# Denominators and numerators issued ahead of the q stack, the reciprocal one slot later

**Trace summary.** How to read it: one execution, slowest core, us unless ns; L and a number is a source line. 1 busy time by engine, 2 the same in 40 slices (tenths; PEclk the granted TensorE clock), 3 DMA queues, 4 the chain that set the end, 5 groups by cost and what they waited for, 6 DMA issues and landing times. The chain is left out here.

```text
span 1222.9 us, 25814 instructions
## 1 busy us (share of the span) xinstructions
PE 873.3 (71%) x7455; PEld 446.6 (37%) x7456; DVE 720.6 (59%) x1753; ACT 596.3 (49%) x1355; POOL 532.5 (44%) x690
## 2 busy tenths in 40 slices
PE   3567777866868668786686967879229999999900
PEld 1223333433334333343333433422115666666600
DVE  1665566866766667666676766852234545555555
ACT  1125644645555455554655645656014455555537
POOL 3103323653534434344344552555424555555661
PEclk9958888988988887787988888987559999999955
DMA  4434346355362553625536355212266222222295
GB/s 97 94 60 105 78 93 135 84 132 117 78 140 71 127 117 77 142 67 122 123 87 138 76 128 124 65 57 52 60 183 182 69 73 72 74 73 71 63 246 167
DMA packets 141403, 125.91 MB, mean 103 GB/s; under 512 B 24299, under 2 KB 127213, under 8 KB 138240
## 3 DMA queue, kind: packets, MB, share of 16 engines
q1 hardware_dynamic: 132864, 107.74, 37.5%
q0 software_dynamic: 8448, 16.93, 4.2%
HBM read 67.51 MB, written 56.83 MB: 102 GB/s over the span
## 5 line engine op out<-in xcount | busy, mean ns | idle before, releaser
L722 ACT ACTIVATE probs<-score 128x512 f32<-128x512 f32 x640 | 363.2, 598 | 352.4 <-PE score L536 348.6
L859 DVE TENSOR_REDUCE part_max<-maxs 128x8 f32<-128x1024 f32 x320 | 388.2, 1219 | 168.7 <-PE maxs L588 165.1
L468 POOL TENSOR_SCALAR_AFFINE_SELECT probs<-probs 128x512 f32<-128x512 f32 (+1 forms) x320 | 174.8, 547 | 422.4 <-ACT probs L722 419.6
L561 PE MATMUL maxs<-k_stack,q_stack 48*128 48x512 bf16 (+3 forms) x1024 | 227.0, 327 | 142.3 <-DVE part_max L859 110.3
L536 PE MATMUL score<-q_stack,k_stack 51*128 51x512 bf16 (+3 forms) x1024 | 256.5, 321 | 19.8 <-ACT probs L722 10.2
L613 PE MATMUL attn<-probs,v_aug 128*32 128x512 f32 (+3 forms) x2048 | 223.0, 512 | 4.5 <-DVE heads_out L873 2.8
L561 PEld LDWEIGHTS maxs<-k_stack,q_stack 48*128 48x128 bf16 x1024 | 73.5, 98 | 317.8 <-DVE part_max L859 155.2
L1119 POOL DMA_INDIRECT expert_results<-res,res_to x136 | 133.6, 982 | 125.1 <-DVE res_to L1248 86.1
L586 PE MATMUL maxs<-ahead,rows_of 64*128 64x256 bf16 (+1 forms) x640 | 160.3, 270 | 0.0
L486 POOL DMA_INDIRECT expert_rows<-image,row_i x128 | 127.7, 998 | 44.1 <-issue 29.2
L1155 PE MATMUL psH<-probs,rowsT 128*128 x272 | 142.7, 607 | 5.0 <-ACT rowsT L1199 4.6
(11 more groups left out here) (152 smaller groups left out, 1070.5 us busy)
## 6 DMA issues: line engine op xcount, KB each, us to landing
parts_q<-q_parts SPq DMA_DIRECT2D x96, 128.0 KB, 2.4
parts_k<-k_parts SPq DMA_DIRECT2D x96, 128.0 KB, 3.0
q_stack<-parts_q SPq DMA_DIRECT2D x32, 384.0 KB
k_stack<-parts_k SPq DMA_DIRECT2D x32, 384.0 KB
rows<-expert_rows SPq DMA_DIRECT2D x136, 65.0 KB
ya<-expert_results SPq DMA_DIRECT2D x32, 256.0 KB, 5.3
heads<-heads_out SPq DMA_DIRECT2D x64, 72.0 KB
x_in<-_attn_hidden_states_dram SPq DMA_DIRECT2D x16, 256.0 KB, 3.1
```

What stands on the lines that cost most here:

```text
L468: pool.affine_select(out=blocks, in_=blocks, compare_op=ALU.is_ge, fill=0.0, base=0, pattern=pattern, channel_multiplier=-1).then_inc(s_tr ...
L561: pe.matmul(bank[:, c0:c0 + P * (i + 1)], qs[lo:lo + MAX_ROW, HP * g + pr, P * i:P * i + P], ks[lo:lo + MAX_ROW, HP * g + pr, 0:P * (i + 1 ...
L722: act.activation(probs[:, g % 2, k, :], score[:, k % 2], ACT.Exp).then_inc(s_exp, 1)
L859: dve.tensor_reduce(part_max[:, kind, :, at:at + 4], maxs[:, (g * MB + m) % 2].rearrange("p c (i t) -> p c i t", t=P), AX.X, ALU.max)\
```

**Timings so far.**

| | before |
|---|---|
| median of 3 runs | 1224.52 us (1222.8 to 1232.02) |
| the profiled execution | 1224.68 us, span 1222.9 us |
| busy | PE 873.3 us (71%), DVE 720.6 (59%), ACT 596.3 (49%), POOL 532.5 (44%) |
| reciprocals (L888) | 16, 553 ns each, first at 156.8, last at 872.1 us |
| VectorE idle before them | 93.2 us in all 16 |
| denominators and numerators, issue to landing | 5.2 and 5.3 us in the window 380 to 440 us |
| rden_all, issue to landing | 3.3 us, median of 16 |
| one batch in the trace | window 390.40 to 435.60 us: PE busy 33.95, DVE 31.95 |
| DMA share, 400 to 407 and 407 to 414 us | 1.01 and 0.71 |
| granted TensorE clock, the same two and 414 to 435 us | 0.75, 0.52 and 1.00 |

**Computes.**

```python
logits = jnp.einsum('bthl,bsl->bhts', q_lat, latent_k) / math.sqrt(l)
logits = jnp.where(causal[None, None], logits, jnp.float32(-1e+30))
attn = jax.nn.softmax(logits, axis=-1)
ctx_lat = jnp.einsum('bhts,bsl->bhtl', attn, latent_v)
heads = jnp.einsum('bhtl,hld->bthd', ctx_lat, v_up)
out = heads.reshape(b, t, h * d) @ Wout.T
x = _layernorm(x + out)
```

**Change tried.** The loads of denominators and numerators get a semaphore each, and are issued ahead of the first half of the stack loads for b+2 instead of after it. VectorE waits for the denominators alone, GpSimd for the numerators. The reciprocal stands at slot (2, 0), after that slot's reduction and the ranking step, where it stood at (1, 4) (or (2, 2) in steps without a batch of their own).

```diff
--- before.py
+++ after.py
@@ -256,7 +256,8 @@
         s_pv = sem("quad_attended")
         s_oc = sem("quad_copied")
         s_hd = sems("heads_stored", STACK)
-        s_nd = sems("numer_denom_loaded", STACK)
+        s_den = sems("denom_loaded", STACK)
+        s_num = sems("numer_loaded", STACK)
         s_rd = sem("recip_made")
         s_rst = sems("recip_stored", STACK)
         s_rl = sems("recip_loaded", STACK)
@@ -364,15 +365,14 @@
                     dst = heads_dram[prev.buf].rearrange("(g q) r t -> q r g t", q=QUAD)
                     for q in range(QUAD):
                         sp.dma_start(dst[q], heads_out[CT * q:CT * q + D + 1]).then_inc(s_hd[prev.buf], 16)
-                if far.exists:
-                    load_stack(far, 0)
                 if prev.exists:
                     sp.wait_ge(s_hd[prev.buf], QUAD * 16 * (prev.round + 1))
                     wait(sp, s_ht, prev.num)
                     sp.dma_start(denom[:], heads_dram[prev.buf][:, D, :].rearrange("h (c t) -> h c t", c=D))\
-                      .then_inc(s_nd[prev.buf], 16)
-                    sp.dma_start(numer[:], heads_dram[prev.buf][:, 0:D, :]).then_inc(s_nd[prev.buf], 16)
+                      .then_inc(s_den[prev.buf], 16)
+                    sp.dma_start(numer[:], heads_dram[prev.buf][:, 0:D, :]).then_inc(s_num[prev.buf], 16)
                 if far.exists:
+                    load_stack(far, 0)
                     if prev.exists:
                         store_parts(far, 1)
                     load_stack(far, 1)
@@ -499,7 +499,7 @@
                         if (g, v) == ((2, 4) if b.exists else (3, 2)) and prev.exists:
 
                             wait_apart(pool, s_rl[prev.buf], 16 * (prev.round + 1), s_passed_pool)
-                            wait_apart(pool, s_nd[prev.buf], 2 * 16 * (prev.round + 1), s_passed_pool)
+                            wait_apart(pool, s_num[prev.buf], 16 * (prev.round + 1), s_passed_pool)
                             wait_apart(pool, s_op, prev.num, s_passed_pool)
                             pool.tensor_tensor(headsT[:], numer[:], rden_all[:], ALU.mult).then_inc(s_ht, 1)
 
@@ -882,9 +882,9 @@
                             rank(done)
                         if (g, m) == (2, 1) and done.exists:
                             place(done)
-                        if (g, m) == ((1, 4) if b.exists else (2, 2)) and prev.exists:
-
-                            dve.wait_ge(s_nd[prev.buf], 2 * 16 * (prev.round + 1))
+                        if (g, m) == (2, 0) and prev.exists:
+
+                            dve.wait_ge(s_den[prev.buf], 16 * (prev.round + 1))
                             dve.reciprocal(rden[:], denom[:]).then_inc(s_rd, 1)
                         if (g, m) == (0, 2) and done.exists:
```

**Outcome.** Change in run time: +4.2%.

The changed kernel takes 1279.42 us, median of four runs (1273.06 to 1287.42), against 1224.2 us before (four runs too): a ratio of 1.0421, 95% interval 1.0373 to 1.0470. It is 4.2% slower. The profiled execution took 1287.42 us, its span is 1285.6 us.

What follows compares the result with a forecast made beforehand. No engine was taken as the limit; VectorE stands at the reciprocal until numerators land. Gains of 1.0 us for each of 13 batches and about 1.5 for each of three last, 17 of 1224.5, gave 1208 us, 8 in 10 between 1186 and 1231.

Steps and rivals of the forecast that it cites:

- The stall at the reciprocal would mostly go: VectorE at the reciprocal: denominators land about when it comes to them, so most of the 6 us a batch goes.
- Most of that gain would be stopped by the k stack: SyncE's queue is not made shorter, so TensorE stands at the k stack: some 80 us possible, 1.0 us a batch taken.
- The k stack lands near 413 us before the change: K stack's load, issued at 408.48: DMA engines full from 400 to 408, landing estimated near 413, TensorE's need at 415.64.
- the gain of 1 to 2 us a batch: TensorE at the k stack: would come there by about 410 and stand until near 414, 1 to 2 us gained.
- Behind the two loads the k stack comes 0.7 to 1.6 us later: SyncE's queue: the two loads push the q stack back, so the k stack lands 0.7 to 1.6 us later, near 414.
- The reciprocals behave alike and would limit the gain too: Reciprocals' store behind the k stack's load: rden_all just in time for GpSimd at 419.13, so about 1 us gained there.
- The last three batches, which load no stacks, gain 1.5 us each: Three last batches, without stack loads: about 1.5 us gained for each.
- The way to the other side: Q and k loads over 2 us later, TensorE's stall moved to the k stack, 1241 us; slower by over 1%: 0.10.

**Why the prediction was wrong.**

The prediction was 1208 us (1186 to 1231), with faster by over 1% at 0.58; the kernel takes 1279 us. The main cause of the measured outcome is that the two loads put in front of the q stack push that stack's transfer out of a wait in which the DMA engines had room, and so delay the k stack that TensorE needs at the start of the fourth quad: it is issued 3.8 us later in the mean of 11 of the 13 batches that load one. With only that order put back, and all else of the change kept, the kernel took 1.0052 times the time before; with that order alone it took 1.0345 times, the whole change 1.0421.

- **The stall at the reciprocal would mostly go.** Right: VectorE's idle time before the 16 reciprocals fell from 93.2 to 21.5 us. The denominators' load was hardly issued earlier (3.36 us after the heads' stores before, 3.15 us after), but it landed 2.0 us after its issue instead of 4.5 (medians), with the q stack no longer in front of it. With the order put back, the separate semaphore and the later slot alone left 63.3 us of the 93.2.
- **Most of that gain would be stopped by the k stack.** Right in kind, but too weak: all of it was. With the order of before and the shorter stall, TensorE waited 49.0 us over 13 batches for the k stack, and the kernel was 0.5% slower, not faster.
- **The k stack lands near 413 us before the change, 2.6 us ahead of its use at 415.64.** This is the first step that failed. It was read from where the DMA engines were full, not from a landing. With the order put back the stack arrived 24.7 us after the batch's first q store; counted from that store in the kernel before (390.60 us) this would be 415.3 us, 0.3 us ahead of the use. The kernels' traces agree: from the issue of the k stack to its arrival it was 6.93 us in the mean after the change and 7.13 us with the order put back, and from its issue at 408.48 to its use at 415.64 there were 7.16 us. There was next to no slack to give, and the gain of 1 to 2 us a batch was not there.
- **Behind the two loads the k stack comes 0.7 to 1.6 us later.** This is the second, and it gave the sign. That estimate counted only issue time on SyncE's queue. The issue of the k stack moved by 2.8 us in the batch shown and by 3.8 us in the mean of 11: about 0.9 us is issue, the rest is that the k parts' stores now stand behind the q stack's 768 KB. They land 5.5 us after their issue instead of 3.0 (medians), and the k stack's load waits for them. With an eighth of the q stack's transfer in 9 of the 13 batches they landed after 2.4 us, and the time was 1262 us (a single run) against 1237 before: about half of the loss was back. A treated batch took 52.4 us, against 52.1 with the old order and 55.0 with the new one on the same chip. The Trainium skill, "DMA: Bandwidth & Descriptors", section "Queues, rings and completion order", states that each DMA engine consumes the descriptors of one queue in ring order. The landing times here, 5.5, 3.0 and 2.4 us for the same store with much, less and little in front of it, agree.
- **The reciprocals behave alike and would limit the gain too.** They came later (GpSimd waited 146.3 us over 13 batches), but they were not the limit. With their store moved ahead of the k parts' stores the heads were normalized 1.9 us sooner in the batch and the kernel took 1.0415 times the time before, no less.
- **The last three batches, which load no stacks, gain 1.5 us each.** This is the third step that failed, and it had no row behind it. In the profiled executions they took 118.0 us instead of 107.6. In the last step the reciprocal's new slot stands ahead of the row indices that GpSimd's scatters wait for, and GpSimd multiplies behind its scatters: from the start of the last stores of the heads to that multiplication it was 16.5 us before and 21.7 after, 21.3 to 21.7 in all five kernels with the new slot, and 18.0 with only the order changed. The step ahead of it took 45.5 us instead of 37.1 (from one normalization to the next), at a granted clock of 0.57 instead of 0.81; why the clock was low there is open.
- **The way to the other side**, a k stack over 2 us late and batches 1.3 us longer, 1241 us, named the mechanism but not its size: a batch grew by 4.2 us in the mean (50.4 to 54.5). The two profiled executions differ by 62.7 us (the one of the changed kernel is its slowest; the medians differ by 55). Of these 50.8 us lie between the first and the thirteenth normalization, 12 times 4.2, and 10.4 in the last three batches. The size of a batch's loss follows from the two steps on the k stack above: without slack, a k stack that comes 3 to 4 us later is paid in full.

The granted clock did not recover either. Before, TensorE stood 6.84 us in the third quad and its clock was 0.50 from 404 to 412 us; after, it stands 9.98 us ahead of the fourth, and is at 0.50 from 431 to 438. TensorE's busy time for the same matmuls rose from 873.3 to 897.0 us. With the order put back the kernel was still 7 us (0.5%) slower; the last step alone is 3.7 us longer there than with only the order changed, on the same chip. What the rest is was not isolated.

**What to carry to other kernels.**

A load that is issued ahead of a wait is partly or wholly carried out in that wait, if the DMA engines have room in it; behind the wait it stands in front of everything that follows on the queue. It is not free ahead of the wait either: here the denominators landed 4.5 us after their issue behind the q stack, and 2.0 us without it. So before two transfers are exchanged on a queue, ask who is next behind them, when that one lands (not when it is issued), and how long before its first use. Where a consumer hardly waits for a transfer the slack may still be a few tenths of a us: an absence of waits does not measure slack. And where a stall is removed that comes once per batch, look for the next arrival in the same batch that was on time only because of it. Where an instruction is given another place on its engine, look at every kind of step it stands in, also at the steps at the end: here the move shortened the wait in the batches and cost 3 to 5 us in the last step.

**What the runs showed of the hardware.**

- The same pair of q stack loads (384 KB each) took SyncE 1.98 us to issue right behind the heads' stores, and 0.82 us after a quiet wait. The six stores of the k parts took 5.2 us right behind the heads' stores, and 3.9 to 4.0 us later in the step (means of 11 batches). That an issue is longer with work still queued is a reading of these times.
- The k stack's load from issue to landing: 6.3 us behind the k parts' stores that had landed, 9.8 us directly behind the q stack's load. Behind another transfer still under way, the same load lands later.
- Moving the q stack lowered the traffic in the wait of 3.2 to 3.4 us from 146 to 54 GB/s, with the same 125.91 MB moved in the whole kernel.
